# Router intermediates in a PSUM bank, norm's small steps on GpSimd, one-step shared expert, and redrawn orders in a macaron transformer block

## What was changed

1. Layer norm: the two small operations that make `neg_mean` and `var_eps` from `moments` go from VectorE to GpSimd, ahead of its power step. A new semaphore, `eps_made`, stands between them and that step.
2. Router: the pairwise differences, the rank and a second copy of the gate values are kept in the gates' own PSUM bank in passes 1 to 7 (in a buffer `first_router` in pass 0), where before they lay in `xn` and in `rank`. The gate operation is done twice, once into SBUF and once into the bank. The bank is given back after "choose" in place of right after the gate operation, and `norm_scale` on ScalarE no longer waits for the router before it overwrites `xn`.
3. Shared expert (n = 0): its collect is one operation over 128x512 where it was four over 128x128.
4. Pass 0: the routed weights are scaled by `unscale` on GpSimd in four group steps ("share"), where VectorE did it in eight, one in each collect.
5. The order strings of all four engines are new.

The rows of the order strings are left out, but for the first of VectorE's.

```diff
@@ -56,6 +56,7 @@
 assert all(UNIT_AT[g * 3 + 1] % P >= HALF and UNIT_AT[g * 3 + 2] % P <= HALF for g in range(NE // 3))
 
 GROUPS = [[0, 1], [2, 3], [4, 5], [6, 7, 8]]
+FIRST_ROUTED = [max(1, of[0]) for of in GROUPS]
 
 ADDED_BY = "VVAAAVAVV"
 FIRST_PART = [PARTS.index((TILES_OF[n][0], n)) for n in range(NE)]
@@ -291,14 +292,17 @@
             self.release(s.use)
 
     def router(self, c):
-        use = self.bank()
-        self.add("gate", c=c, use=use, ready=self.xn_left, xn_left=self.xn_left)
+        use = self.hold_filled()
+        self.add("gate", c=c, use=use, ready=self.xn_left)
+        if c == 0:
+            self.release(use)
         self.gate_left = use
-        self.xn_left = c
         yield
-        self.add("rank", c=c)
+        self.add("rank", c=c, use=use)
         yield
-        self.add("choose", c=c)
+        self.add("choose", c=c, use=use)
+        if c > 0:
+            self.release(use)
         yield
         self.add("route", c=c, left=self.route_left[c % 2])
 
@@ -397,6 +401,8 @@
         def collect(i):
             while collects and collects[0][0] < i:
                 _, n, use, done = collects.pop(0)
+                if c == 0 and n in FIRST_ROUTED:
+                    self.add("share", g=FIRST_ROUTED.index(n))
                 self.add("collect", c=c, b=b, n=n, use=use, done=done, stream=self.stream_at[b])
                 self.release(use)
                 self.route_left[c % 2] = use
@@ -680,45 +686,45 @@
     "S": "spread_max", "U": "scale_units", "A": "measure_attention", "W": "split_attention_weight",
     "N": "native_hidden", "O": "multiply_native", "C": "copy_weights", "Q": "split_gate_weights",
     "B": "gate_weights", "R": "range_gather", "X": "range_scale", "Y": "sum_columns", "H": "last_hidden",
-    "L": "load_expert", "D": "store"}
+    "L": "load_expert", "D": "store", "E": "share"}
 
 ORDER = {
     "gpsimd": (
...
     ),
     "tensor": (
...
     ),
     "scalar": (
...
     ),
     "vector": (
-        "nMMzgGrSUOOPPPPGhjPhSUPPhMMMPPhPPchGPhhSUPPhMMMchMhPPPcGhSPUhhnPPchRPPXhhcPhQzPcPhhPPhhchgrhhhhjchcn"
...
+        "nMMzgGrSUPPPOOPGPjhhSPPUhPPPhMMMPPchGhSUhhPPMMMMchhPPPcGhhPShUnPPcRhPXPPhchhhcPPhzPQPchghhrjhhhhcchn"
...
     ),
 }
 
@@ -806,8 +812,7 @@
 
         gate = sb("gate", [P, NT, E])
         top = sb("top", [P, NT])
-        ahead_by = xn[:, :, :].rearrange("p t d -> p (t d)")[:, 0:NT * E * E].rearrange("p (t i j) -> p t i j", t=NT, i=E)
-        rank = sb("rank", [P, NT, E])
+        first_router = sb("first_router", [P, 3 * NT * E + NT * E * E])
         shifted = sb("shifted", [P, NT, E])
         expo = sb("expo", [P, NT, E])
         chosen = sb("chosen", [P, NT, E])
@@ -879,11 +884,13 @@
         rstd_made = signal("rstd_made")
         w_top_made = signal("w_top_made")
         var_made = signal("var_made")
+        eps_made = signal("eps_made")
         xn_made = signal("xn_made")
         shift_made = signal("shift_made")
         chosen_made = signal("chosen_made")
         shares_made = signal("shares_made")
         route_made = signal("route_made")
+        route_shared = signal("route_shared")
         bias_made = signal("bias_made")
         sums_made = signal("sums_made")
         exps_made = signal("exps_made")
@@ -930,6 +937,14 @@
         v_heads = lambda v, t, half: v[:, t, half * PAIRS:(half + 1) * PAIRS, 0:HEAD]
         by_head = lambda ps: ps[:, :].rearrange("p (h d) -> p h d", d=HEAD)
         over = lambda a: a[:, :].unsqueeze(2).broadcast_to([P, NT, E])
+
+        def router_places(c, use):
+
+            ps, pairs = psum[use.bank] if c else first_router, 2 * NT * E
+            by_expert = lambda at: ps[:, at:at + NT * E].rearrange("p (t n) -> p t n", t=NT)
+            ahead_by = ps[:, pairs:pairs + NT * E * E].rearrange("p (t i j) -> p t i j", t=NT, i=E)
+            return by_expert(NT * E), ahead_by, by_expert(pairs + NT * E * E)
+
         kind_of = lambda c: w_scale[:, c // 2:c // 2 + 1]
 
         def raw_free(q, s):
@@ -1036,6 +1051,10 @@
                     q.wait_ge(var_made, s["i"] + 1)
                     q.wait_ge(consts_made, consts)
                     q.wait_ge(xn_made, s["i"])
+                    pool.tensor_scalar(neg_mean[:, :], moments[:, :, 0], -1.0, None, ALU.mult)
+                    pool.tensor_scalar(var_eps[:, :], moments[:, :, 1], LN_EPS, X_SCALE ** -2, ALU.add, ALU.mult
+                                       ).then_inc(eps_made)
+                    q.wait_ge(eps_made, s["i"] + 1)
                     pool.tensor_tensor(rstd[:, :], var_eps[:, :], neg_half[:, :], ALU.pow).then_inc(pow_made)
                     q.wait_ge(pow_made, s["i"] + 1)
                     pool.tensor_tensor(xn_shift[:, :], neg_mean[:, :], rstd[:, :], ALU.mult).then_inc(rstd_made)
@@ -1085,6 +1104,14 @@
                         done = pool.tensor_tensor(of, of, unscale[:, 1:NE].unsqueeze(2).broadcast_to([P, E, NT]),
                                                   ALU.mult)
                     done.then_inc(route_made)
+                elif kind == "share":
+                    g = s["g"]
+                    of = slice(FIRST_ROUTED[g], GROUPS[g][-1] + 1)
+                    q.wait_ge(units_scaled, g + 1)
+                    q.wait_ge(route_made, 1)
+                    weights = route[0][:, of, :]
+                    pool.tensor_tensor(weights, weights, unscale[:, of].unsqueeze(2).broadcast_to([P, len(range(E + 1)[of]), NT]),
+                                       ALU.mult).then_inc(route_shared)
                 elif kind == "split_hidden":
                     g, pair = glu[s["g"]], s["pair"]
                     q.wait_ge(glu_high, s["k"] + 1)
@@ -1376,8 +1403,6 @@
                         q.wait_ge(x_low, left.n)
                     elif isinstance(left, Use):
                         q.wait_ge(filled[left.bank], left.f + 1)
-                    elif left is not None:
-                        q.wait_ge(route_made, left + 1)
                     for t in range(NT):
                         done = act.activation(xn[:, t, :], xs[:, b * NT + t, :], ACT.Identity, bias=xn_shift[:, t:t + 1],
                                               scale=rstd[:, t:t + 1])
@@ -1609,11 +1634,8 @@
                         chained(v.bn_stats(stats[:, t, :], xs[:, b * NT + t, :]))
                     chain()
                     for t in range(NT):
-                        chained(v.bn_aggr(moments[:, t, :], stats[:, t, :]))
-                    chain()
-                    v.tensor_scalar(neg_mean[:, :], moments[:, :, 0], -1.0, None, ALU.mult)
-                    v.tensor_scalar(var_eps[:, :], moments[:, :, 1], LN_EPS, X_SCALE ** -2, ALU.add, ALU.mult
-                                    ).then_inc(var_made)
+                        done = v.bn_aggr(moments[:, t, :], stats[:, t, :])
+                    done.then_inc(var_made)
                 elif kind == "split_gate_weights":
                     q.wait_ge(gate_high, 1)
                     v.scalar_tensor_tensor(wgl[:, :], wg[:, :], w_scale[:, CHUNKS // 2:], wgh[:, :], ALU.mult,
@@ -1623,43 +1645,50 @@
                     xh, xl = xnT[s["halves"]]
                     low_of(split, psum[split.use.bank][:, :], xh[:, :], xl[:, :])
                 elif kind == "gate":
-                    c, use, left = s["c"], s["use"], s["xn_left"]
-                    ps = psum[use.bank]
-                    rows_i = gate[:, :, :].unsqueeze(3).broadcast_to([P, NT, E, E])
+                    c, use = s["c"], s["use"]
+                    gate_there, ahead_by, _ = router_places(c, use)
+                    rows_i = gate_there.unsqueeze(3).broadcast_to([P, NT, E, E])
                     rows_j = gate[:, :, :].unsqueeze(2).broadcast_to([P, NT, E, E])
                     q.wait_ge(filled[use.bank], use.f + 1)
                     q.wait_ge(small_in, 32)
-                    raw = ps[:, 0:NT * E].rearrange("p (t n) -> p t n", t=NT)
+                    raw = psum[use.bank][:, 0:NT * E].rearrange("p (t n) -> p t n", t=NT)
                     bias = bias_b[:, :].unsqueeze(1).broadcast_to([P, NT, E])
-                    if isinstance(left, Turned):
-                        made = v.scalar_tensor_tensor(gate[:, :, :], raw, w_pow[:, CHUNKS // 2:], bias, ALU.mult, ALU.add)
-                    else:
-                        made = v.tensor_tensor(gate[:, :, :], raw, bias, ALU.add)
-                    made.then_inc(drained[use.bank])
-                    q.wait_ge(drained[use.bank], use.n + use.d)
+                    for to in (gate[:, :, :], gate_there):
+                        if c > 1:
+                            made = v.scalar_tensor_tensor(to, raw, w_pow[:, CHUNKS // 2:], bias, ALU.mult, ALU.add)
+                        else:
+                            made = v.tensor_tensor(to, raw, bias, ALU.add)
+                        if c == 0 and to is gate_there:
+                            made.then_inc(drained[use.bank])
+                            q.wait_ge(drained[use.bank], use.n + use.d)
```

(70 more changed lines are left out.)

## The program it belongs to

```python
def _L0_ffn_ref(x, Wg, routing_bias, W1, W2, W3, Ws1, Ws2, Ws3):
    gate = einsum('bsd,ed->bse', x, Wg) + routing_bias
    _, top_idx = top_k(gate, 4)
    mask = one_hot(top_idx, 8).sum(-2)
    weights = softmax(where(mask > 0, gate, -inf)) * mask
    out = _swiglu(x, Ws1, Ws2, Ws3)                 # shared expert
    # every routed expert e: eo[e] = _swiglu(x, W1[e], W2[e], W3[e])
    return out + einsum('ebsd,bse->bsd', eo, weights)

x = inputs                                          # [4, 512, 128] f32
x = x + 0.5 * _L0_ffn_ref(_layernorm(x), ...)
x = x + _L0_attn_ref(_layernorm(x), W_qkv, W_out)   # causal softmax attention
x = x + 0.5 * _L0_ffn_ref(_layernorm(x), ...)
```

## The kernel as it stood

| | value |
|---|---|
| time, median of 3 runs | 658.38 us (656.68 to 659.45) |
| the profiled execution's own time | 657.2 us |
| its span in the trace | 655.5 us |
| PE (TensorE matmul) busy | 635.9 us, 97% |
| DVE (VectorE) busy | 606.1 us, 92%, 1701 instructions |
| ACT (ScalarE) busy | 564.2 us, 86% |
| POOL (GpSimd) busy | 492.2 us, 75%, 589 instructions |
| granted TensorE clock, mean | 0.997 |
| chain of work that ended last | PE 74%; DVE 16%; issue 4%; ACT 2%; DMA 2%; POOL 1% |

### Its profile

The page is one execution under the profiler, slowest core; times in us unless marked ns, Lnnn a source line. Parts: engine busy times, 40 slices in busy tenths (PEclk is TensorE's granted clock), DMA queues, the critical chain, the costliest instruction groups (busy, mean ns, idle before and its releaser), DMA issues.

```text
span 655.5 us, 20989 instructions
## 1 busy us (share of the span) xinstructions
PE 635.9 (97%) x7846; PEld 413.6 (63%) x7846; DVE 606.1 (92%) x1701; ACT 564.2 (86%) x1110; POOL 492.2 (75%) x589
## 2 busy tenths in 40 slices
PE   5699999999999999999999999999999999999997
PEld 3376665556667566667657666656665667656566
DVE  4898899999999999999999999999999999988986
ACT  6898997999999899999988999977999996475654
POOL 3254766698999688889878899976889997564745
PEclk9899999999999999999999999999999999999999
DMA  7900000468899178787855697873588785100000
GB/s 202 279 3 1 1 1 2 79 114 141 148 138 157 15 146 138 120 129 144 129 81 100 122 153 140 123 121 65 94 144 139 132 156 94 33 18 2 18 2 17
DMA packets 226489, 62.97 MB, mean 96 GB/s; under 512 B 213202, under 2 KB 225620, under 8 KB 226388
## 3 DMA queue, kind: packets, MB, share of 16 engines
q1 hardware_dynamic: 226388, 61.64, 53.9%
HBM read 7.87 MB, written 1.05 MB: 14 GB/s over the span
## 4 chain that ended last, share of the span: by engine, by line
PE 74%; DVE 16%; issue 4%; ACT 2%; DMA 2%; POOL 1%; SPq 1%; DVEq 0%; ACTq 0%; POOLq 0%
PE bank L1128 22%; PE bank L1129 20%; PE bank L1130 20%; PE bank L1298 6%; PE bank L1261 4%; DVE probs L1771 4%; DVE glu L1680 3%; DVE xs L1710 2%; DVE glu L1685 2%; DMA pT<-paired 1%; POOL paired L1095 1%; PE bank L1163 1%; DVE ql L1520 1%; DVE stats L1609 1%; DVE vl L1520 1%
## 5 line engine op out<-in xcount | busy, mean ns | idle before, releaser
L1091 POOL TENSOR_TENSOR glul<-glu,gluh 128x512 f16<-128x512 f32 x191 | 219.1, 1162 | 75.5 <-ACT gluh L1467 75.4
L1095 POOL TENSOR_TENSOR paired<-probs,paired 128x512 f16<-128x512 f32 x160 | 184.3, 1163 | 25.5 <-ACT paired L1492 24.5
L1446 ACT ACTIVATE glu<-bank,tanh_scale 128x512 f32<-128x512 f32 x167 | 112.6, 680 | 42.2 <-PE bank L1130 41.1
L1484 ACT ACTIVATE probs<-probs,exp_bias 128x128 f32<-128x128 f32 (+3 forms) x256 | 129.5, 552 | 3.1 <-POOL exp_bias L1103 2.6
L1771 DVE CUSTOM_DVE_ANT_0 probs<-bank,causal,score_scale 128x128 f32<-128x128 f32 (+3 forms) x256 | 127.1, 546 | 3.1 <-PE bank L1298 1.6
L1128 PE MATMUL bank<-w3h,gluh 128*128 128x128 f16 x708 | 124.7, 219 | 0.9 <-DVE w1l L1520 0.8
L1467 ACT ACTIVATE gluh<-glu 128x512 f16<-128x512 f32 x191 | 113.4, 622 | 13.7 <-DVE glu L1685 13.7
L1130 PE MATMUL bank<-w3h,glul 128*128 128x128 f16 x708 | 124.5, 219 | 0.0
L1129 PE MATMUL bank<-w3l,gluh 128*128 128x128 f16 x708 | 124.5, 219 | 0.0
L1685 DVE SCALAR_TENSOR_TENSOR glu<-glu,bank 128x512 f32<-128x512 f32 x167 | 114.7, 687 | 5.8
L1680 DVE SCALAR_TENSOR_TENSOR glu<-glu,bank 128x512 f32<-128x512 f32 x167 | 113.6, 680 | 6.3 <-ACT glu L1446 5.8
(11 more groups left out here) (236 smaller groups left out, 1616.7 us busy)
## 6 DMA issues: line engine op xcount, KB each, us to landing
pT<-paired SPq DMA_TRANSPOSE x160, 3.2
attention_raw<-in_L_attn_W_qkv SPq DMA_DIRECT2D x6, 256.0 KB, 5.4
xs<-in_L_attn_inputs SPq DMA_DIRECT2D x4, 256.0 KB, 4.7
vh<-in_L_ffn_W SPq DMA_DIRECT2D x6, 128.0 KB
pT<-in_L_ffn_W SPq DMA_DIRECT2D x6, 128.0 KB
out<-xs SPq DMA_DIRECT2D x3, 256.0 KB, 2.6
raw_more<-in_L_ffn_W SPq DMA_DIRECT2D x4, 128.0 KB
attention_raw<-in_L_attn_W_out SPq DMA_DIRECT2D x2, 256.0 KB, 6.5
```

Source lines behind the costliest of these rows:

```text
L1091: pool.tensor_tensor(glul[pair][:, :], g[:, :], gluh[pair][:, :], ALU.subtract).then_inc(glu_low)
L1095: pool.tensor_tensor(paired[n % PAIRED][:, 1, :], probs[n % PROBS][:, :], paired[n % PAIRED][:, 0, :], ALU.subtract).then_inc(probs_low)
L1446: act.activation(g[:, :], psum[b1.bank][:, :], ACT.Tanh, scale=tanh_scale[:, j:j + 1]).then_inc(tanh_made)
L1484: e = act.activation(pr[:, at:at + (qt + 1) * P], pr[:, at:at + (qt + 1) * P], ACT.Exp, bias=exp_bias[:, gp % 2, qt, head:head + 1], scale ...
```

## A guess before measuring

The prediction took VectorE, nearly full in the middle, and PE to share the bound. It counted a third of about 10.5 us less VectorE work, 3.5 us, and zero for new orders: from 658.38 us to about 654.5 us, range 648 to 661.

## On the chip

New time over old: 0.9952, so close to no change.

| | before | changed |
|---|---|---|
| time, median of 6 runs | 658.1 us | 654.94 us (654.16 to 655.87) |
| ratio, 95% interval | 1 | 0.9952 (0.9936 to 0.9968) |
| the profiled execution's own time | 657.2 us | 654.98 us |
| its span | 655.5 us | 653.2 us |

A forecast was written before the change was run, and what follows sets the result against it.

The forecast's parts named there:

- VectorE and PE share the bound in the middle: Middle of the kernel: VectorE busy 96.63 us of 100 beside a PE that never goes idle; both bound the time.
- VectorE loses about 10.5 us of work: VectorE over the whole kernel: net about 10.5 us less work, of 606.1 us.
- The shared expert's 2.9 us: Shared expert's collects on VectorE: 8.9 us become eight operations over 128x512, 6.0 us, saving 2.9 us.
- The norm steps: Layer norm: the two small steps leave VectorE, 4.0 + 4.0 = 8.0 us.
- the scaling in pass 0: Pass 0: the scaling leaves VectorE, 1.8 us.
- The router: Router on VectorE: second gate operation in eight passes adds 1.9 us; steps using PSUM may cost some tenths more.
- a third of this shows in the time, 3.5 us: Whole kernel: a third of VectorE's 10.5 us lies on the path, 3.5 us; PE largely refills the rest.
- the new orders count as zero: Order strings: the new orders are counted as zero, with a spread of some us either way.
- GpSimd's 6 us more stay off the path: GpSimd: some 6 us added, each norm a few tenths longer, off the path where the norm is done ahead.
- The way to the other side: Router's bank hold through rank and choose stalls seven passes about 1 us each: 662 us; slower by over 0.5%, 0.14.

## Afterwards

### Why the prediction was right, and where it was not

The main cause of the measured 3.2 us (658.1 to 654.94 us) is that VectorE was freed of small operations and of their waits behind GpSimd. Two of the four parts that take work off it, the norm's steps on GpSimd and the shared expert in one step, bring 2.1 us by themselves in the old orders (658.87 to 656.76 us). In the new orders, putting the norm's steps back on VectorE cost 6.0 us (660.89 us), and putting the router's intermediates back in SBUF 6.7 us (661.65 us). With the new orders alone the kernel took 673.42 us. The waits can be counted: VectorE operations that last over 0.15 us longer than the shortest of their kind and shape, each beside a GpSimd operation, are 9.0 us too long in sum in the kernel before, 23.4 us with the new orders alone, and 2.6 us in the changed kernel (12, 33 and 3 operations).

The prediction was 654.5 us, in a range from 648 to 661, from a sum of about 10.5 us less VectorE work, a third of it on the path, and nothing for the new orders. (658.38 - 3.5 is 654.9, not 654.5.) It gave "faster by over 0.5%" the greatest chance, 0.52; the measured 0.48% lies just short of that, in "within 0.5%", which it gave 0.34. That the number came so close is in part luck, as the steps show.

- That VectorE and PE share the bound in the middle: held. VectorE's share of the chain fell from 16% to 11%, PE's busy time did not move (635.9 and 635.7 us), and what was gained are gaps of PE, 2.0 us of them between 400 and 500 us. Putting VectorE's time back, with PE's work the same, lengthened the kernel each time.
- That VectorE loses about 10.5 us of work: it lost 11.0 us (606.1 to 595.1 us). The sum was right by errors that cancel. A group's busy time overlaps at its edges with its neighbours', so each part is counted here as the time in which VectorE ran nothing else, worked out from the traces of the two kernels. The shared expert's 2.9 us came as forecast (3.0). The norm steps gave 6.1 us and not 8.0, the scaling in pass 0 1.1 and not 1.8. The router was booked as 1.9 us of added work and some tenths more for PSUM; it fell by 3.2 us instead, second gate operation included. Against it, small operations that scale the experts' weights in pass 0 grew by 2.2 us, as they now meet GpSimd more often. These make 11.1 us.
- That a third of this shows in the time, 3.5 us: 3.2 of 11.0 us did, 0.29. For this change as a whole the number was right, but by luck: it was a price for work taken off, and the measured 3.2 us also hold whatever the new orders cost or give. As a price of VectorE's time it is not one: in the new orders, putting the norm steps back cost 6.0 us for 8.1 us of VectorE's time, and the router's intermediates back in SBUF 6.7 us for 9.2 us, about 0.7 in both; in the old orders the norm's and the shared expert's parts gave 2.1 us for 6.0 us, 0.35.
- That the new orders count as zero: this step failed. They are neither neutral nor a gain by themselves, but cost 14.5 us on the kernel before, because its small operations then met GpSimd (621.6 us busy in place of 606.1 us). The old orders kept most of them apart: `shifted` had a median of 184 ns in the old ones, 1138 ns in the new. What the new orders do once those operations are gone or out of GpSimd's way is open: all the edits in the old orders were not tried. One sign says that some harm may be left: with the norm and the shared expert as before in the new orders, VectorE was as busy as in the kernel before (605.9 against 606.1 us), and the kernel took 0.5% longer (662.16 us).
- That GpSimd's 6 us more stay off the path: not tested by itself. It gained 6.2 us, and its share of the chain rose from 1% to 5%, so it is nearer to the path than it was.
- The way to the other side, about 1 us of PE stall in each of seven passes from the bank that the router holds: no sign of it. No wait of PE in the changed kernel's profile is released by the choose step; with the router's intermediates in SBUF, where the router takes longer, there was one, of 0.4 us. The hold by itself was not tried, nor was the wait that ScalarE's norm no longer makes.

What the prediction missed is one mechanism. It read 333 ns for a norm step on 4 numbers to a partition as its price. The view of the line shows min, median and max of 169, 170 and 1092 ns: half of the 333 ns was waiting. A mean far above the median of such small operations is the sign to look for.

### What to carry to other kernels

Where VectorE is nearly full and GpSimd runs operations of a microsecond beside it, look at the small VectorE operations' min, median and max, not at their means; here one that took 0.18 us alone and sometimes 1.14 us was waiting for GpSimd. To put one of its inputs in PSUM, or to give the small step to GpSimd, took this wait away. Orders that came with these edits cost 14.5 us without them, so the gain or loss of an order is not to be added to those of the edits that it comes with.

### What the runs showed of the hardware

- A VectorE subtraction over 128x32 took 179 to 186 ns free and up to 1.16 us when it met a GpSimd operation of 1.16 to 1.43 us; it ended about 0.05 us after that one. This was so with both inputs in SBUF. A tensor_scalar over 128x4 from SBUF to SBUF, with one such input, took 155 to 170 ns free and up to 1.23 us, and ended 0.02 to 0.03 us after GpSimd's. A reduction from SBUF stayed at 420 ns and the same subtraction with one input in PSUM at 183 to 186 ns, also inside GpSimd operations.
- VectorE can wait through GpSimd operations that start after it, where these run back to back: `var_eps`, recorded from 429.67 us on, took 1.20 us and ended with one recorded from 429.69 us on. With the norm and shared expert's parts alone in the old orders, a subtraction that takes 0.42 us free took 4.19 us, while three such operations started and ended.
- GpSimd is held up too: with the router's intermediates in SBUF, 8 of its 400 operations over 128x512 took over 1.3 us (median 1.16 us); in the changed kernel none did.
- One operation over 128x512 from PSUM kept VectorE busy for 0.74 us where four over 128x128, which overlap, kept it busy for 8.9 / 8 = 1.11 us.
